# Join stage of a fused GNN block: the output bias as a 128-row matmul with the identity in place of a one-row matmul

## The diff under test

The bias is loaded into all 128 partitions, and the first matmul of each tile's group multiplies it with the 128x128 identity (`ident`, f32) where it multiplied a row of ones with the bias row. Each row of the bank still receives `bout`.

```diff
-                bout_row = tmp("bout_row", [1, C])
+                bout_bc = tmp("bout_bc", [P, C])
...
-                        sp.dma_start(bout_row[:, :], bout.rearrange("(a b) -> a b", a=1)).then_inc(js_in, 16)
+                        sp.dma_start(bout_bc[:, :], bout.partition_broadcast(P)).then_inc(js_in, 16)
...
-                            pe.matmul(bank[b][:, 0:C], ones[0:1, :], bout_row[:, :], start=True, stop=False)
+                            pe.matmul(bank[b][:, 0:C], ident[:, :], bout_bc[:, :], start=True, stop=False)
```

## The program it belongs to

```python
def _L0_mix_ref(x, Wqkv, Wout, bout):
    ...
    out = jnp.einsum('bhnd,bhde->bhne', q, dots) / n
    out = out.transpose(0, 2, 1, 3).reshape(b, n, HEADS * DIM_HEAD)
    return jnp.einsum('bnf,cf->bnc', out, Wout) + bout
...
xn = _layernorm(x, axis=-1)
x = x + _L0_gnn_ref(xn, edge_index, L0_gnn_W, L0_gnn_a_src, L0_gnn_a_dst) + _L0_mix_ref(xn[None], L0_mix_Wqkv, L0_mix_Wout, L0_mix_bout)[0]
x = x + _L0_ffn_ref(_layernorm(x, axis=-1)[None], L0_ffn_gate_w, ...)[0]
```

## Baseline

| | us |
|---|---|
| median of 3 runs | 1948.43 (1946.64 to 1949.23) |
| profiled execution | 1953.98 |
| its span | 1952.5 |
| TensorE matmul busy | 1502.4 (77%) |
| VectorE busy | 900.0 (46%) |
| GpSimd busy | 997.3 (51%) |

### Its profile

One profiled execution on the slowest core, in us unless ns is written; L12 is line 12 of the kernel. 1 busy time (PEld: TensorE's weight loads), 2 busy tenths in 40 slices (PEclk: granted clock), 3 DMA queues, 4 the chain that ended last, 5 costly groups with the idle time before them and its releaser, 6 DMA issues. The chain is left out here.

```text
span 1952.5 us, 34129 instructions
## 1 busy us (share of the span) xinstructions
PE 1502.4 (77%) x9524; PEld 1179.8 (60%) x9524; DVE 900.0 (46%) x2154; ACT 543.6 (28%) x1442; POOL 997.3 (51%) x992
## 2 busy tenths in 40 slices
PE   1840888888887999999998887882699999999100
PEld 1630554444455887777777465561599999999100
DVE  6479434444445655555551545543122222222488
ACT  0455322222222333332321023233133333333100
POOL 1434777777777778787876023435133333332000
PEclk7875999999998999999999555555799999999655
DMA  9515666666665554445545332334656487764442
GB/s 329 167 61 195 171 168 168 171 172 175 173 170 152 139 135 133 135 133 138 137 133 134 104 92 81 121 108 117 204 182 227 156 277 239 265 219 156 151 160 84
DMA packets 179411, 313.85 MB, mean 161 GB/s; under 512 B 22961, under 2 KB 119285, under 8 KB 178956
## 3 DMA queue, kind: packets, MB, share of 16 engines
q0 software_dynamic: 51168, 154.61, 28.5%
q1 hardware_dynamic: 125804, 156.17, 24.6%
q10 hardware_dynamic: 2400, 2.62, 0.4%
HBM read 315.86 MB, written 60.78 MB: 193 GB/s over the span
## 5 line engine op out<-in xcount | busy, mean ns | idle before, releaser
L775 POOL DMA_INDIRECT got<-table,idx x627 | 681.8, 1087 | 217.0 <-issue 147.4
L877 PE MATMUL bank<-got,onehot 128*128 128x264 bf16 x1881 | 298.2, 280 | 81.0 <-DMA got<-table,idx 78.4
L925 PE MATMUL bank<-region,kvz 128*128 128x264 bf16 x2352 | 305.9, 275 | 0.0
L877 PEld LDWEIGHTS bank<-got,onehot 128*128 128x128 bf16 x1881 | 170.8, 99 | 175.0 <-DMA got<-table,idx 115.9
L1907 POOL DMA_INDIRECT moe_d<-region,goal x114 | 112.2, 984 | 292.0 <-DVE region L1887 288.6
L925 PEld LDWEIGHTS bank<-region,kvz 128*128 128x128 bf16 x2352 | 226.6, 98 | 28.4
L1862 ACT ACTIVATE region<-bank,b1T 128x128 f32<-128x128 f32 x456 | 130.4, 368 | 335.9 <-PE bank L1818 335.9
L808 ACT CAST kvz<-bank 128x392 bf16<-128x392 f32 x256 | 124.5, 486 | 293.5 <-PE bank L914 292.0
L1887 DVE TENSOR_TENSOR region<-bank,b_bc 128x256 f32<-128x256 f32 x114 | 48.4, 425 | 330.3 <-PE bank L1828 330.3
L1531 POOL DMA_INDIRECT slots_x<-region,slot x98 | 98.3, 1003 | 192.7 <-issue 96.6
L886 PE MATMUL bank<-kvz,region 128*128 128x512 f32 x392 | 183.0, 611 | 0.4
(11 more groups left out here) (277 smaller groups left out, 2006.3 us busy)
## 6 DMA issues: line engine op xcount, KB each, us to landing
region<-in_L_ffn_w SPq DMA_DIRECT2D x116, 512.0 KB
kvz<-in_L_ffn_w SPq DMA_DIRECT2D x112, 512.0 KB
region<-slots_x SPq DMA_DIRECT2D x114, 128.5 KB, 3.5
region<-xnT_d SPq DMA_DIRECT2D x98, 128.0 KB, 2.4
region<-moe_d SPq DMA_DIRECT2D x6, 1792.0 KB, 7.6
got<-table,idx POOLq DMA_INDIRECT x627, 3.2
table<-region SPq DMA_DIRECT2D x7, 1386.0 KB
xnT_d<-region SPq DMA_DIRECT2D x49, 128.0 KB
```

Of the source, the lines that this page charges most:

```text
L775: pool.indirect_dma_start(got[:, i, :, :].rearrange("p q c -> p (q c)"), None, table, bass.IndirectOffsetOnAxis(ap=idx[:, u, i:i + 1], axis=0)
L877: m = pe.matmul(bank[u][:, 0:ROW], onehot[:, i, :], got[:, i, q, :], start=i == 0 and q == 0, stop=i == SLICES - 1 and q == PARTS - 1)
L925: m = pe.matmul(bank[4 + u][:, 0:ROW], pair_counts[u][:, t, :], parts[:, t, q, :], start=t == 0 and q == 0, stop=t == TILES - 1 and q == P ...
```

## Forecast, written ahead of the run

TensorE was taken to set the pace inside a group of the join; 12 us of shorter bias pairs, 18 and 45 us of clock, less 3 counted twice, made 72 us at best; 60 us taken, 1888 us, range 1868 to 1932.

## Measured

Run time went down by 3.8%.

The kernel after takes 1872.45 us (median of 4 runs, 1872.29 to 1876.59), beside 1948.83 us for the kernel before: the ratio is 0.9615, with a 95% interval of 0.9599 to 0.9632. That is 76.4 us less. The profiled execution took 1872.53 us with a span of 1871.0 us, against a span of 1952.5 us before. The profiled execution of the kernel before, at 1953.98 us, was some 5 us slower than the median of its kernel, so the two spans lie 81.5 us apart and the medians 76.4 us.

The account below looks back on a forecast made before the run.

Parts of the forecast that it names:

- The clock as the larger term: In the join, TensorE's granted clock of 0.50 was expected to rise once the one-row matmul went: 18 us plus 45 us.
- Its rival: In the join's tiles: pauses at each switch of shape, about 0.2 us, keep the clock low, whatever the rows; no chance given.
- The price of a low clock in a group: In five groups, four or five tiles each at about 2.1 us in place of 4.33: roughly 9 us each, 45 us.
- The first stretch: From the join's start to the end of the first group: the clock rises, worth about 18 us.
- The bias matmul's own time: Over the join: bias pair at the mix's 0.93 us, 0.22 us less a tile, up to 0.35 us; about 12 us.
- the return within groups: In each group after its pause: clock back some 5 us in; held uncertain, so 60 us taken; without it about 1920 us.
- the sum of 72 us: Over the whole join, at best: 12 + 18 + 45 - 3 us, the 3 us being counted twice.
- the likeliest case: Whole kernel: 60 us off, 1888 us; chance of faster by over 0.2% was 0.93.

## Afterwards

### Why the prediction was right, and what it mis-sized

The main cause of the measured outcome is the granted clock of TensorE in the join, the stage that adds the bias to a product of 128-row matmuls, the mix, for each of 49 tiles. With the one-row bias matmul the clock stayed at 0.50 (1.2 GHz) over the whole 306 us of the stage, although TensorE was busy for 31.12 of the 37 us of a group of seven tiles. With the bias over 128 rows it rises to 1.00 (2.4 GHz) 5 us after the first mix and again 5 to 7 us into each of the next five groups; a tile then takes 1.91 us in place of 4.33 us. The stage lost about 80 of the 81.5 us between the two spans.

- The clock as the larger term. The prediction said that the one-row matmul was what kept the clock down, and that a bias over full rows would let it rise. That was right. Its rival is the pause that TensorE makes where it changes between few and many rows, and two runs speak against it: with the full rows kept and the pauses put back by one tiny one-row matmul a tile, the kernel took 1879.8 us, ratio 0.963, and with two of them a tile 1888.5 us, ratio 0.968, and the clock rose in both. With the one-row matmul kept but its stream shortened by bf16 the kernel took 1879.6 us, ratio 0.967, with a high clock in most groups.
- What counts as full. With the bias over 64 rows the kernel took 1948.8 us, ratio 0.998: the clock stayed low but in one group of the traced execution. I had expected half the rows to suffice before that run, and that was wrong. Whether the clock answers to the number of rows in steps or evenly between 64 and 128 was not tried, nor whether rows of zeros would do, nor a bias over 128 rows without the identity: the 64-row run also had a constant in place of it.
- The price of a low clock in a group. The prediction put 9 us on each of five groups, 45 us. The five groups gained 55.7 us, 12.7 us each in the first three. In the 64-row kernel two successive groups with the same 92 matmuls lasted 26.3 us at a clock of 0.83 and 37.0 us at 0.50, so 10.7 us of it is the clock. The other 2 us go with the change of row count: the group at 0.83 there took 26.3 us and the groups with a tiny one-row matmul a tile took 26.4 us, beside 24.2 us in the kernel after. The term was undersized because it counted only four or five tiles, at 2.1 us each. A tile went at 1.91 us, and the two mixes that close a group and the ranking matmul behind them became faster too: from the first of these mixes to the ranking matmul it was 6.17 us and is 3.89 us, and VectorE's wait of 2.40 us for that matmul went.
- The first stretch, up to the first transpose of the second group. The prediction gave the clock 18 us there, and part of its 12 us of shorter bias pairs. Both together measured 24.0 us.
- The bias matmul's own time. The prediction gave it 12 us over the stage, from 0.22 to 0.35 us a tile at the low clock; at that clock 0.45 us was measured from mix to mix (3.15 to 2.70 us). Putting the pauses back cost between 3 us (by the ratios, 0.9615 and 0.9630) and 7 us (by the spans, 1871.0 and 1877.8 us): 2.3 us in each of three groups, partly offset where a wait for scattered rows was 1.62 us and not 6.11 us. Leaving the bias matmul out altogether gained 5 to 7 us more, at a lower clock in the groups. Both totals are below the 12 us; the clock is the main term.
- The step that failed is the last one: "as the return within groups is uncertain, I take 60 us off". The clock returned in every group that still had mixes, so the sum of 72 us should have stood, and it was itself 4 us short of the 76.4 us measured. The time, 1872.45 us, lies in the range of 1868 to 1932 us, near its low end; the likeliest case was 15.6 us too slow.
- What was given back. In the fourth of the five groups two scatters of rows were issued behind a 2 MB load of the expert biases, where all had been issued ahead of it before, and VectorE waited 6.11 us for the scattered rows. Without this wait that group would have gained some 5 us more, an estimate from the 12.7 us of its neighbours and its own 7.9 us.

The Trainium skill says, in TensorE: Matmul & The Clock Gate, section "What's actually happening", that the clock is set by how busy TensorE has recently been. By the busy time of the profile alone this case does not come out so: in the join before, TensorE had work in 39.35 of 45 us and the granted clock was 0.50, and in the kernel after it had work in 24.85 of 30 us and the clock was 1.00. The rows of the long streams made the difference. The same page of the Trainium skill says, in section "Step-by-step: what each phase is for", that the time of a weight load does not depend on the number of rows; the trace agrees: at the low clock the two loads of the first bias pair take 0.50 us with one row and with 128.

### What to carry to other kernels

Where TensorE looks busy for tens of microseconds and its granted clock stays at 0.50, look for long streams over few rows, such as a bias as one row: the same values spread over 128 rows and multiplied with the identity take the same number of instructions, and here the clock went from 0.50 to 1.00 for most of each group. If the row must stay, make its stream short (bf16 took one pass where f32 took an instruction pair), and leave other matmuls at full rows. When TensorE gets faster, look at which engine sets the pace next and which loads now start ahead of transfers that others wait for.

### What the runs showed of the hardware that was not expected

- A bias over 64 rows kept the clock at 0.50 in most groups, nearly as well as one row did, and its pair took the same 1.15 us until the mix starts (1083.18 to 1084.33 us in that run's timeline), against 1.01 us with 128 rows.
- With 28 full-row matmuls ahead of the stage and the one-row bias kept, the clock held through 12 us of alternating one-row and mix matmuls (window 1085 to 1097 us, 1.00), though from the low level the same sequence did not raise it in the first 22 us of the kernel before. It then fell at about 1099 us, while TensorE went on working, so these matmuls did not hold it for long either. This is one execution, the slowest of nine.
- A one-row matmul costs a pause at each change of shape: a one-row stream of 8 columns added 0.41 us a tile at the low clock (2.70 to 3.11 us). The weight loads show it: in the kernel before the first mix loads its weights only when its matmul starts (both 1081.52 us, after 0.65 us without a load), and so does the one with 64 rows; with 128 rows in both the load starts 0.43 us ahead of the matmul (1079.91 and 1080.34 us).
